# Segment sums of a graph layer: column parts of 32, and one instruction for all groups of a step

**Trace summary.** How to read it: one execution, slowest core, us unless ns; L and a number is a source line. 1 busy time by engine, 2 the same in 40 slices (tenths; PEclk the granted TensorE clock), 3 DMA queues, 4 the chain that set the end, 5 groups by cost and what they waited for, 6 DMA issues and landing times.

```text
span 2755.3 us, 93668 instructions
## 1 busy us (share of the span) xinstructions
PE 1920.5 (70%) x33622; PEld 1757.9 (64%) x33622; DVE 1477.9 (54%) x3663; ACT 997.3 (36%) x4304; POOL 882.4 (32%) x931
## 2 busy tenths in 40 slices
PE   1187777777767677777777677777776777777785
PEld 0176666666767666666667666666666666666674
DVE  8975554454545454545555445555454545454565
ACT  1113333333333342434334333433343324243445
POOL 1514333233333323242333332423333332324210
PEclk9588888788877887887888788978787888888896
DMA  3232322233332323232323233323333232323243
GB/s 113 35 79 66 75 74 68 69 78 74 76 69 71 76 70 71 72 80 69 78 66 80 69 76 73 79 63 78 74 75 73 68 76 70 73 68 80 69 102 61
DMA packets 507265, 202.36 MB, mean 73 GB/s; under 512 B 470303, under 2 KB 487428, under 8 KB 506492
## 3 DMA queue, kind: packets, MB, share of 16 engines
q1 hardware_dynamic: 475877, 186.76, 26.8%
q0 software_dynamic: 28000, 7.22, 3.1%
q10 hardware_dynamic: 2865, 1.61, 0.3%
HBM read 192.50 MB, written 2.99 MB: 71 GB/s over the span
## 4 chain that ended last, share of the span: by engine, by line
PE 56%; issue 21%; another core or an unknown queue 10%; DVE 9%; DVEq 1%; ACT 1%; DMA 1%; ACTq 0%; SPq 0%
PE found L1135 38%; PE seg L1169 11%; PE seg L1159 5%; PE edge_h L1149 2%; DVE big L794 1%; DVE perm L884 1%; DVE by_rank L738 1%; DVE big L739 1%; DMA big<-in_src_dram 1%; DVE by_rank L912 1%; DVE by_rank L739 1%; DVE big L738 1%; DVE mid L869 0%; ACT by_rank L640 0%
## 5 line engine op out<-in xcount | busy, mean ns | idle before, releaser
L1135 PE MATMUL found<-table,big 128*128 128x128 f16 (+4 forms) x18432 | 1238.7, 229 | 609.0 <-issue 483.5
L1135 PEld LDWEIGHTS found<-table,big 128*128 128x128 f16 x18432 | 1084.0, 108 | 734.0 <-issue 583.6
L552 POOL DMA_INDIRECT vals_p<-h_ext,idx_t x875 | 863.3, 987 | 1696.2 <-PE seg L1159 1469.7
L614 ACT ACTIVATE mid<-mid,wgt_t 128x64 f32<-128x64 f16 x2250 | 563.7, 333 | 292.9 <-DVE mid L869 291.7
L850 DVE COPY_PREDICATED found<-bits,found 125x512 f32<-125x512 uint8 (+1 forms) x270 | 158.6, 588 | 589.0 <-PE found L1135 519.9
L614 ACT ACTIVATE sel_p<-hit_p,wgt_t 128x64 f32<-128x64 f16 x875 | 227.6, 335 | 666.5 <-issue 390.6
L1169 PE MATMUL seg<-mid 128*47 128x64 f32 (+1 forms) x9000 | 433.2, 272 | 20.4 <-DVE acc L903 14.2
L1169 PEld LDWEIGHTS seg<-mid 128*47 128x47 f32 (+1 forms) x9000 | 401.7, 169 | 24.9 <-DVE acc L903 11.5
L794 DVE TENSOR_SCALAR big<-low_all,own 128x2004 f16<-128x2004 f16 x580 | 402.5, 736 | 4.6 <-DMA low_all<-low_dram 3.9
L903 DVE SCALAR_TENSOR_TENSOR acc<-seg,count_s,acc 113x64 f32 x450 | 127.9, 284 | 220.5 <-issue 177.8
L895 DVE SCALAR_TENSOR_TENSOR acc<-seg,count_p,acc 97x64 f32 x175 | 49.5, 283 | 355.3 <-issue 352.1
(11 more groups left out here) (135 smaller groups left out, 555.5 us busy)
## 6 DMA issues: line engine op xcount, KB each, us to landing
low_all<-low_dram SPq DMA_DIRECT2D x144, 501.0 KB
mid<-in_edge_attr_dram SPq DMA_DIRECT2D x450, 160.0 KB
vals_p<-in_edge_attr_dram SPq DMA_DIRECT2D x180, 160.0 KB
vals_p<-h_ext,idx_t POOLq DMA_INDIRECT x875
big<-in_dst_dram SPq DMA_DIRECT2D x1, 1562.5 KB
big<-in_edge_weight_dram SPq DMA_DIRECT2D x1, 1562.5 KB
h_ext<-mid SPq DMA_DIRECT2D x2, 781.2 KB
big<-in_src_dram SPq DMA_DIRECT2D x1, 1125.0 KB
```

Source lines behind the costliest of these rows:

```text
L552: pool.indirect_dma_start(vals_p[:, slot_of(q), j, R:F], None, h_ext, bass.IndirectOffsetOnAxis(ap=idx_t[:, q * J + j:q * J + j + 1], axis=0),
L614: last = nc.scalar.activation(sel[:, j, :], hit[:, j, :], ACT.Copy, scale=wgt_t[:, bass.ds(tile + j, 1)])
L1135: last = nc.tensor.matmul(found[x % 2][:, r * P:r * P + n], hot[:, x // 2 % 2, a, col:col + P], rows, start=(a == 0 and part == 0), stop=( ...
```

**Starting point.**

| | before |
|---|---|
| time of the profiled execution, us | 2757.0 |
| span of the profile, us | 2755.3 |
| mean granted TensorE clock, share of full | 0.815 |
| TensorE matmuls (PE), busy us, share, count | 1920.5, 70%, 33622 |
| TensorE weight loads (PEld) | 1757.9, 64%, 33622 |
| VectorE (DVE) | 1477.9, 54%, 3663 |
| ScalarE (ACT) | 997.3, 36%, 4304 |
| GpSimd (POOL) | 882.4, 32%, 931 |
| chain that ended last: PE / issue / unknown queue / DVE | 56% / 21% / 10% / 9% |

**Reference program.**

```python
h = jnp.maximum(_layernorm(x, axis=-1), 0.0)          # x: 12500 nodes x 16
# inside: h = h @ W_node.T ; rf = edge_attr @ W_review.T   (edge_attr: 400000 x 64)
m = (h[src] + rf) * edge_weight                        # 400000 edges, dst sorted
x = x + jax.ops.segment_sum(m, dst, num_segments=12500)
```

**Change tried.** Each sum is made in three parts of columns, 0 to 31, 32 to 63 and 64 to the end (80 for p, 96 for s), which lie on the partitions of the same numbers; the gap in `acc`, `w_rows` and `w_cols` is gone, and `base_row` moves into row 96 of the array that holds `acc`. The casts of marks (`rel_of_s`), the window one-hots (`hits_s`), the permutation one-hots (`make_perm`) and the copies of node rows (`place_h`) of a step's one or two s groups are made in one instruction each; `make_perm` is for the same groups as before. At the end of a turn, the last two additions stand between the four parts of the split, behind its first two. The clearing of the two `seg` banks at the start is dropped, and step 1 of a turn waits for all earlier additions.

```diff
-CUT = 47
-SECOND = P // 2
-def row_of(f):
-    return f if f < CUT else f - CUT + SECOND
...
+SORTED_STEPS = sum(bool(s) for s in SUMS)
+def slots_of(x):
+    first = SUMS[x][0] % RS
+    return slice(first, first + len(SUMS[x]))
...
-        acc = sb("acc", [row_of(FS), N + WINDOW])
-        base_row = sb("base_row", [1, NG], I32)
+        acc_raw = sb("acc", [P, N + WINDOW])
+        acc = acc_raw[0:FS, :]
+        base_row = acc_raw[FS:FS + 1, 0:NG].bitcast(I32)
...
-                def place_h(u, g):
-                    act.wait_ge(unsorted, ps * NSG + u * GROUPS + SUMS[step_of(g)][-1] + 1)
-                    nc.scalar.copy(vals_s[:, g % RS, :, R:FS],
-                                   edge_of(g).rearrange("p (q f) -> p q f", f=2 * H)).then_inc(h_placed, 1)
+                def place_h(u, x):
+                    n = len(SUMS[x])
+                    if n:
+                        act.wait_ge(unsorted, ps * NSG + u * GROUPS + SUMS[x][-1] + 1)
+                        nc.scalar.copy(vals_s[:, slots_of(x), :, R:FS],
+                                       edge_h[(x + 1) % 2][:, 0:n * HP].rearrange("p (s q f) -> p s q f", q=J, f=2 * H)).then_inc(h_placed, 1)
...
-                def make_perm(u, g):
-                    pairs = pos_t[:, bass.ds(u, 1), g * J:(g + 1) * J, :].rearrange("p o q i -> p (o q) i")
+                def make_perm(u, x):
+                    n = len(SUMS[x])
+                    if n:
+                        pairs = pos_t[:, bass.ds(u, 1), SUMS[x][0] * J:(SUMS[x][0] + n) * J, :].rearrange("p o q i -> p (o q) i")
...
-                    for g in groups_unsorted(0):
-                        make_perm(t + 1, g)
+                    make_perm(t + 1, 1)
+                    split_ranks(u, 0)
+                    split_ranks(u, 1)
                     add_of_s(STEPS - 1, 0)
+                    split_ranks(u, 2)
                     add_of_s(STEPS - 1, 1)
-                    split_ranks(u)
+                    split_ranks(u, 3)
...
+                parts_p = ((0, 32), (32, 64), (64, 80))
+                parts_s = ((0, 32), (32, 64), (64, 96))
...
-                        for low, high in ((0, CUT), (CUT, FS)):
-                            last = nc.tensor.matmul(seg_s(g)[row_of(low):row_of(high - 1) + 1, :], vals_s[:, g % RS, j, low:high], sel_s[:, g % RS, j, :],
+                        for low, high in parts_s:
+                            last = nc.tensor.matmul(seg_s(g)[low:high, :], vals_s[:, g % RS, j, low:high], sel_s[:, g % RS, j, :],
                                                     start=(j == 0), stop=(j == J - 1))
...
+                    if x == 1:
+                        pe.wait_ge(acc_step, before)
```

More of the change, by code:

```diff
@@ L98, in step_of @@
     return [y for y in range(STEPS) if g in SUMS[y]][0]
+SORTED_STEPS = sum(bool(s) for s in SUMS)
+def slots_of(x):
+    first = SUMS[x][0] % RS
+    assert first + len(SUMS[x]) <= RS
+    return slice(first, first + len(SUMS[x]))
 def place_p(x):
@@ L242, in bass_gnn_preln @@
         ones = sb("ones", [P, P])
-        w_rows = sb("w_rows", [H, row_of(FS)])
-        w_cols = sb("w_cols", [row_of(FS), BLOCK])
+        w_rows = sb("w_rows", [H, FS])
+        w_cols = sb("w_cols", [FS, BLOCK])
         span = sb("span", [C, 3, J])
@@ L275, in bass_gnn_preln @@
         chain = sem("chain")
-        seg_zero = sem("seg_zero")
         var_done = sem("var_done")
@@ L359, in seg_p @@
         def seg_p(x):
-            return seg[x % 2][0:row_of(F), 0:WINDOW]
+            return seg[x % 2][0:F, 0:WINDOW]
         def seg_s(g):
@@ L364, in seg_s @@
             n = 1 + g - SUMS[x][0]
-            return seg[x % 2][0:row_of(FS), n * WINDOW:(n + 1) * WINDOW]
+            return seg[x % 2][0:FS, n * WINDOW:(n + 1) * WINDOW]
         def edge_of(g):
@@ L395, in _ @@
             sp.dma_start(wgt_f, edge_weight.rearrange("(c e) o -> c (e o)", c=C)).then_inc(wgt_in, 16)
+            sp.dma_start(w_rows[:, 0:R], w_review).then_inc(w_in, 16)
+            sp.dma_start(w_rows[:, R:F], w_node).then_inc(w_in, 16)
+            sp.dma_start(w_rows[:, F:FS], w_node).then_inc(w_in, 16)
             sp.wait_ge(zeros_made, 1)
[L397 to L400, removed]
             for i in range(2):
@@ L511, in _ @@
             pool.wait_ge(ident_zero, 2)
-            nc.gpsimd.affine_select(out=h_only[:], in_=h_only[:], compare_op=ALU.is_ge, fill=0.0, base=-row_of(R),
+            nc.gpsimd.affine_select(out=h_only[:], in_=h_only[:], compare_op=ALU.is_ge, fill=0.0, base=-R,
                                     pattern=[[0, 1]], channel_multiplier=1)
@@ L515, in _ @@
                                     pattern=[[-1, P]], channel_multiplier=1).then_inc(ident_done, 1)
-            nc.gpsimd.memset(w_rows[:, CUT:SECOND], 0.0)
             nc.gpsimd.memset(zeros[:], 0.0).then_inc(zeros_made, 1)
@@ L530, in _ @@
             nc.gpsimd.memset(turn_i[:], 0).then_inc(made, 1)
-            nc.gpsimd.memset(acc[:], 0.0).then_inc(acc_step, 1)
+            nc.gpsimd.memset(acc, 0.0).then_inc(acc_step, 1)
             pool.wait_ge(h_stored, 16)
@@ L581, in _ @@
             act.wait_ge(turned, FIRST_W + 1)
-            nc.scalar.copy(w_cols[:, 0:H], turn_bank[FIRST_W % 4][0:row_of(FS), 0:H]).then_inc(placed, 1)
+            nc.scalar.copy(w_cols[:, 0:H], turn_bank[FIRST_W % 4][0:FS, 0:H]).then_inc(placed, 1)
             for i, (k, m) in enumerate(rank_parts):
@@ L618, in rel_of_p, with rel_of_s @@
                     nc.scalar.copy(rel_p[:, slot], rel_t[:, bass.ds(q * J, J)].unsqueeze(2).to_broadcast([P, J, 2])).then_inc(rel_p_in, 1)
-                def rel_of_s(u, g):
-                    nc.scalar.copy(rel_s[:, g % RS], rel_t[:, bass.ds(u * LISTS + (QT + g * J), J)].unsqueeze(2).to_broadcast([P, J, 2])
-                                   ).then_inc(rel_s_in, 1)
+                def rel_of_s(u, x):
+                    n = len(SUMS[x])
+                    if n:
+                        rows = rel_t[:, bass.ds(u * LISTS + (QT + SUMS[x][0] * J), n * J)].rearrange("p (s j) -> p s j", j=J)
+                        nc.scalar.copy(rel_s[:, slots_of(x)], rows.unsqueeze(3).to_broadcast([P, n, J, 2])).then_inc(rel_s_in, 1)
                 def sel_of_p(q, slot):
@@ L628, in sel_of_s @@
                 def sel_of_s(u, g):
-                    act.wait_ge(hit_s_in, ps * NSG + u * GROUPS + g + 1)
+                    act.wait_ge(hit_s_in, ps * (SORTED * SORTED_STEPS) + u * SORTED_STEPS + step_of(g))
                     weigh(sel_s[:, g % RS], hit_s[:, g % RS], u * LISTS + (QT + g * J)).then_inc(sel_s_in, 1)
-                def place_h(u, g):
-                    act.wait_ge(unsorted, ps * NSG + u * GROUPS + SUMS[step_of(g)][-1] + 1)
-                    nc.scalar.copy(vals_s[:, g % RS, :, R:FS],
-                                   edge_of(g).rearrange("p (q f) -> p q f", f=2 * H)).then_inc(h_placed, 1)
+                def place_h(u, x):
[4 more added lines that the diff above has]
+                                       edge_h[(x + 1) % 2][:, 0:n * HP].rearrange("p (s q f) -> p s q f", q=J, f=2 * H)).then_inc(h_placed, 1)
                 def round_ranks(u):
@@ L647, in _ @@
                     if step + 3 >= STEPS:
-                        for g in SUMS[step + 3 - STEPS]:
-                            rel_of_s(0, g)
+                        rel_of_s(0, step + 3 - STEPS)
                     if step + 2 in FIRST_STEPS:
@@ L656, in _ @@
                         if step > 1:
-                            for g in SUMS[step]:
-                                place_h(t, g)
+                            place_h(t, step)
                         for x in ([2, 3] if step == 0 else [step + 3]):
@@ L662, in _ @@
                                 rel_of_p(t * PER_STEPS + q, slot_of(q))
-                        for g in SUMS[(step + 3) % STEPS]:
-                            rel_of_s(t if step + 3 < STEPS else t + 1, g)
+                        rel_of_s(t if step + 3 < STEPS else t + 1, (step + 3) % STEPS)
                         if step == 0:
@@ L667, in _ @@
                                 sel_of_s(t, g)
-                            for g in SUMS[1]:
-                                place_h(t, g)
+                            place_h(t, 1)
                         if step + 2 in P_STEPS:
@@ L681, in _ @@
                             sel_of_s(SORTED - 1, g)
-                    for g in groups_unsorted(step):
-                        place_h(SORTED - 1, g)
+                    if step + 1 < STEPS:
+                        place_h(SORTED - 1, step + 1)
                     if step + 3 < STEPS:
-                        for g in SUMS[step + 3]:
-                            rel_of_s(SORTED - 1, g)
+                        rel_of_s(SORTED - 1, step + 3)
                     if step + 2 < STEPS:
@@ L704, in _ @@
             dve.sem_inc(pass_open, 1)
-            for i in range(2):
-                nc.vector.memset(seg[i][:], 0.0).then_inc(seg_zero, 1)
             dve.wait_ge(x_in, 16)
@@ L743, in _ @@
```

(85 more changed lines are left out.)

**Estimate beforehand.** The prediction took TensorE to bound the kernel, with idle time ahead of look-ups read mostly as instruction supply. Its terms, +90 +50 -75 us, summed to +65 us, so 2823 us, with 2700 to 2910 us 8 times in 10.

**Effect.** Change in run time: +1.1%.

The changed kernel takes 2785.98 us (median of 10 runs, 2780.15 to 2803.4) against 2757.66 us of the kernel before: 1.0112 times as long, 95% interval 1.0088 to 1.0136, or 28.3 us slower. The profiled execution took 2789.85 us, with a span of 2788.1 us and a mean granted TensorE clock of 0.810 (0.815 before).

What follows compares the result with a forecast made beforehand.

Steps and rivals of the forecast that it cites:

- The side: Whole kernel: the changed kernel was forecast slower, chance 0.67, against 0.27 for faster and 0.06 for the same.
- +90 us for the supply of more instructions: TensorE's idle time ahead of look-ups: 6,250 more sum matmuls at 14.4 ns each for instruction supply cost about 90 us.
- +50 us for the pace of the sums: TensorE's sums: 30 matmuls at 24 ns take 0.72 us, 20 took 0.56; 100 us over 625 groups, half counted.
- -75 us for the split's new place and the merged instructions: Idle time ahead of look-ups that is not issue, 125.5 us: 75 us of it credited as saved.
- The prediction's way to a faster kernel: TensorE's sums: three parts run side by side, instructions supplied meanwhile, 75 us saved, 2683 us; chance of faster 0.27.

**Why the prediction was right on the side and wrong on the size.**

**The main cause.** Summing in three parts adds 12,500 instructions (6,250 matmuls and as many weight loads) to TensorE's program and makes no sum faster; the time is lost at the end of each of the loop's 17 turns. A turn has 16 steps of look-ups, and its last step grew from 18.14 to 19.87 us: 17 x 1.73 = 29 us, against 28.3 us measured. In that step the gather of the last p group (five indirect DMAs of GpSimd) runs, the 16 transposes and the loop branch behind them come late, and with them the signals that ScalarE and VectorE wait for: the branch 1.65 us after the first transpose instead of 0.12, the next look-up 8.27 us after it instead of 6.97. In the changed kernel's own trace the last step takes 20.07 us in the 14 turns with a late branch and 18.45 us in the two where it comes early. Every kernel here with three parts and all gathers, wherever its instructions lay in memory, had the branch at 1.63 to 1.66 us in the mean, every one with two parts and all gathers at 0.12 to 0.13 us. Three parts alone made the kernel 0.5% slower (2771.53 us); the rest of the change alone (the merged instructions and the additions behind the split, with sums in two parts) made it 0.2% slower (2768.04 us, interval from none to 0.4%); together they make 1.1%. By the traces the 0.4% that the two do not add up to lies in steps 0 to 14: three parts alone make these 2.41 us shorter a turn (and the last step 3.00 us longer), the rest alone makes them 1.28 us longer (and the last step 0.86 us shorter), both together 0.47 us longer. Why is open.

**The side** was right, slower, and 2785.98 us lies in the range of 2700 to 2910 us, but the loss is 28 us and not the 65 us forecast. The step that failed is the sum of three terms, +90 +50 -75 us, each mis-sized. The two that the third part was to cost, 140 us together, measured 14 us with three parts alone; the 75 us that the rest was to save measured a loss of 5 to 8 us with the rest alone. The errors have opposite signs and partly cancel, so that the time came near is luck.

**+90 us for the supply of more instructions, at 14.4 ns a matmul.** This was 483.5 us of unexplained idle time over 33,622 matmuls. The price was an average, and the idle time does not go by the count: it hangs on the indirect DMAs of GpSimd. With 850 of the 875 left out, the kernel before took 1759.34 us. Each gather costs some 4.6 us of gaps, with either number of parts, so that some 350 more matmuls in a turn left the gaps of steps 0 to 14 as they were (40.54 and 40.56 us a turn). Only the end of the turn paid, with 29 us in place of 90. That TensorE is short of instructions in the gaps beside a gather is argued, not shown: no other engine's signal ends them, and the sequencer's own branch is late as well. A rival stands: a gather may hold up TensorE's signals and not its instructions, for ScalarE's cast begins 5.35 us after the first transpose in the kernel before and 0.75 us when the 850 DMAs are left out. Without the gathers the shortage is read: the changed kernel then stops ahead of the same look-up of the last step in all 17 turns, 32.2 us in all, and goes on 1.3 to 1.6 us after a block of the instruction queue has landed. It is small: without the 850 DMAs the changed kernel has 48.7 us of unexplained idle time ahead of the look-ups, where the kernel before shows none. The loop branch itself takes 4.3 us in the kernel before and 3.6 us in the changed one (means of 16 turns).

**+50 us for the pace of the sums.** This was half of what 24 ns a matmul would cost. Nothing of it came: 60 matmuls of 32 columns take the 1.12 us of 40 matmuls of 47 and 49 at the same clock. The price came from ten short matmuls of another kind at 24 ns, taken for a floor; the sums now run at 19 ns a matmul. The prediction's way to a faster kernel had this right, that the parts run side by side; it fell with the 75 us that it also counted on.

**-75 us for the split's new place and the merged instructions.** The split is VectorE's last work of a turn, which the next turn's first look-ups wait for; the change puts the last two additions between its parts. The idle time ahead of look-ups that has a known cause went from 125.5 (609.0 - 483.5) to 131.0 us (503.9 - 372.9). The new order does shorten the turn's end, by 0.86 us with two parts and, in the changed kernel beside three parts alone, from 21.14 to 19.87 us. But what it saves is taken by the steps behind it, in part at one place: TensorE's wait for the permutation one-hots is 9.8 us in the kernel before, 1.7 us with three parts alone, 16.4 us in the changed kernel and 26.5 us with the rest of the change alone, as the first group's permutation now waits for one instruction that makes both groups' one-hots. VectorE's and ScalarE's saved time (34 and 24 us busy) lay off the path. The new wait of step 1 for all earlier additions shows nowhere: TensorE's waits for additions ahead of the s sums are 14.2 us before and 11.8 us after.

**What to carry to other kernels.**

An average price, idle time over a count, is worth little until one has looked at when the idle time falls: here nine tenths of the gaps stood beside a gather, and five lines of the timeline with GpSimd's DMAs among them would have shown it. Before a matmul is split further, the pace of its pieces is worth reading: here sixty took the 1.12 us of forty, nothing was gained, and the added instructions showed at the loop's end (19.87 us instead of 18.14), where a branch and a gather meet. A merged one-hot saved instructions on the engine that makes it, and handed its first half over later (TensorE waited 26.5 us for it instead of 9.8 with the rest of the change alone). Where an effect comes and goes between turns, the turns of one trace with and without it can be compared, which needs no further run.

**What the runs showed of the hardware that was not expected.**

- Without 850 of GpSimd's 875 indirect DMAs the kernel before went from 2757 to 1759 us, and the mean granted TensorE clock from 0.815 to 0.938, though all 875 moved 7.2 of 202 MB and GpSimd was busy with them for 863 us.
- While a gather runs, what waits for TensorE's signals starts late as well: in the kernel before ScalarE's cast of the transposes begins 5.35 us after the first of them (3.12 to 6.21 us in 16 turns), and 0.75 us after it in all 16 turns without the gathers.
- Without the gathers the longer loop stops at one and the same matmul in all 17 turns, for 1.1 to 3.4 us, and goes on 1.3 to 1.6 us after an instruction block has landed.
- Column parts of 64 and 32 did not overlap on TensorE (40 matmuls in 4.88 us, starts 80 to 152 ns apart); parts of 47 and 49 on partitions from 0 and 64 did (40 in 1.12 us, the two of a pair 5 ns apart), and so did three parts of 32 on partitions from 0, 32 and 64 (60 in 1.12 us, the three within 8 ns), all at a granted clock of 1.00.
- Moving TensorE's loop by 48, 96 or 224 instructions changed nothing that could be measured: 2757.14 us with 48 against 2757.66 us of the kernel before, 2790.68 us with 96 and 2782.34 us with 224 against 2785.98 us of the changed one.
- Instructions reached TensorE in blocks of 16,384 bytes, one for every 253.3 to 257.2 instructions between branches in all ten runs, 63.7 to 64.7 bytes an instruction.
